# Full-row score matmuls, with zeros beside each head's K, in the first three units of an attention and mixture-of-experts kernel

## What was changed

In units 0 to 2, K of head h lies in a tile of its own in its 64 partitions, with zeros in the other 64; it is multiplied with all 128 rows of Q, and one triangle matmul of 128 rows takes the place of two of 64. K of these units is copied out of PSUM in two instructions of 64 partitions. The later units keep the earlier form. GpSimd clears the zeros at the start, and the tile of zeros for the routed list moves into the room of `hid`.

```diff
-        kT = sb("kT", [P, SETS, SEQ])
+        kz = sb("kz", [P, SETS, 2, SEQ])
...
+            for h in range(2):
+                nc.gpsimd.memset(kz[(1 - h) * HDIM:(2 - h) * HDIM, :, h, :], 0.0).then_inc(zeros, 1)
+                pool.wait_ge(zeros, h + 1)
...
+            def copy_qk(k, u, src):
+                s = u % SETS
+                if k == 0:
+                    nc.scalar.activation(qT[:, s, :], src, ACT.Copy).then_inc(qk_ready, 1)
+                elif u < WIDE:
+                    for h in range(2):
+                        d = slice(h * HDIM, (h + 1) * HDIM)
+                        ins = nc.scalar.activation(kz[d, s, h, :], src[d, :], ACT.Copy)
+                    ins.then_inc(qk_ready, 1)
+                else:
+                    if u < WIDE + SETS:
+                        act.wait_ge(zeros, 2)
+                    nc.scalar.activation(kz[:, s, 0, :], src, ACT.Copy).then_inc(qk_ready, 1)
...
-            def scores(h, s, i, at, lo, hi):
+            def scores(h, u, i, at, lo, hi):
+                s = u % SETS
+                if u < WIDE:
+                    return nc.tensor.matmul(ps[:, at + lo:at + hi], kz[:, s, h, P * i:P * (i + 1)], qT[:, s, P * i + lo:P * i + hi],
+                                            start=True, stop=lo > 0)
                 d = slice(h * HDIM, (h + 1) * HDIM)
-                return nc.tensor.matmul(ps[:, at + lo:at + hi], kT[d, s, P * i:P * (i + 1)], qT[d, s, P * i + lo:P * i + hi],
+                return nc.tensor.matmul(ps[:, at + lo:at + hi], kz[d, s, 0, P * i:P * (i + 1)], qT[d, s, P * i + lo:P * i + hi],
                                         start=True, stop=lo > 0)
...
-            def triangle(h, part, at):
+            def triangle(h, u, part, at):
+                if u < WIDE:
+                    return nc.tensor.matmul(ps[:, at:at + P], ident_bf[:, :], tri_bf[:, :], start=False, stop=True) if part == 0 else None
...
                 if k == 0:
                     pe.wait_ge(consts, 3)
                     pe.wait_ge(triangles, 4)
+                    pe.wait_ge(zeros, 2)
```

More of the change, by code:

```diff
@@ L42 @@
 LOAD_UNIT = 8
+WIDE = 3
 FINAL = 4
@@ L180, in program @@
         ones_bf = sb("ones_bf", [P, P], BF16)
-        zero_row = sb("zero_row", [P, EMB])
         gwT = sb("gwT", [P, EXPERTS])
@@ L219, in program @@
         vs = pair_buf
+        zero_row = hid[:, :, :].rearrange("p w c -> p (w c)")[:, 0:EMB]
         rt = shared[:, :, :].rearrange("p a c -> p (a c)").rearrange("p (k t e) -> p k t e", k=6, e=EXPERTS)
@@ L237, in program @@
         consts, zero_row_set, list_zero, triangles = sem("consts"), sem("zero_row_set"), sem("list_zero"), sem("triangles")
+        zeros = sem("zeros")
         dve_step, pool_step, chain_step = sem("dve_step"), sem("pool_step"), sem("chain_step")
@@ L528, in copy_first_xnT @@
                     nc.scalar.activation(xnT[:, g * BANK:(g + 1) * BANK], ps[:, (4 + g) * BANK:(5 + g) * BANK], ACT.Copy).then_inc(xnT_ready, 1)
+            def copy_qk(k, u, src):
[11 more added lines that the diff above has]
+                    nc.scalar.activation(kz[:, s, 0, :], src, ACT.Copy).then_inc(qk_ready, 1)
             def copy_first(k):
                 act.wait_ge(proj_ready, k + 1)
-                nc.scalar.activation((qT, kT)[k][:, 0, :], ps[:, 2 * k * BANK:(2 * k + 2) * BANK], ACT.Copy).then_inc(qk_ready, 1)
+                copy_qk(k, 0, ps[:, 2 * k * BANK:(2 * k + 2) * BANK])
             act.wait_ge(consts, 1)
@@ L547, in copy @@
                     act.wait_ge(proj_ready, 2 * idx + "QK".index(kind) + 1)
-                    nc.scalar.activation((qT, kT)["QK".index(kind)][:, idx % SETS, :], place(use), ACT.Copy).then_inc(qk_ready, 1)
+                    copy_qk("QK".index(kind), idx, place(use))
                 elif kind == "N":
@@ L693, in item @@
                     pe.wait_ge(triangles, 4)
-                s = u % SETS
+                    pe.wait_ge(zeros, 2)
                 if n < 2 * BIG:
@@ L698, in item @@
                     at2 = 2 * BANK * slot_of(("item", k + 1))
-                    scores(0, s, i, at, 0, BANK)
+                    scores(0, u, i, at, 0, BANK)
                     slot_free(("item", k + 1))
-                    scores(1, s, i, at2, 0, BANK)
+                    scores(1, u, i, at2, 0, BANK)
                     for part in range(2):
[L703 to L706, removed]
+                        triangle(0, u, part, at)
+                        triangle(1, u, part, at2)
+                    scores(0, u, i, at, BANK, width(i)).then_inc(scores_ready, 1)
+                    scores(1, u, i, at2, BANK, width(i)).then_inc(scores_ready, 1)
                 else:
+                    ins = None
                     for both in [ITEM[n][k:k + 2] for k in range(0, len(ITEM[n]), 2)]:
                         for h, i, off in both:
-                            scores(h, s, i, at + off, 0, width(i))
+                            scores(h, u, i, at + off, 0, width(i))
                         for part in range(2):
                             for h, i, off in both:
-                                ins = triangle(h, part, at + off)
+                                ins = triangle(h, u, part, at + off) or ins
                     ins.then_inc(scores_ready, 1)
```

## The computation

```python
xn = layernorm(x)                                   # x: (4, 1024, 128)
Q, K, D = (einsum('bse,ned->nbsd', xn, W) for W in (WQ, WK, WV_down))
scores = triu(einsum('nbsd,nbSd->nbsS', K, Q) / sqrt(64))
scores = where(scores == 0, float32.min, scores)
attn = softmax(scores, axis=-1)
v_down = einsum('nbss,nbsd->nbsd', attn, D)         # the diagonal of attn
s = xn + mean over heads of einsum('nbsd,nde->nbse', v_down, WV_up)
g = silu(experts(xn))                               # router, best 2 of 16, gate/up/down
out = x + s * g
```

## Where the time went without the edit

| | |
|---|---|
| time, median of 3 runs | 904.47 us (901.78 to 906.85) |
| profiled execution | 904.74 us, span 902.8 us, mean granted clock 0.946 |
| TensorE busy | 785.6 us, 87% |
| VectorE busy | 707.3 us, 78% |
| ScalarE busy | 686.9 us, 76% |
| GpSimd busy | 222.2 us, 25% |
| score matmuls, L678, 1,536 | 407.9 us, 543 ns each |
| triangle matmuls, L685, 1,024 | 168.2 us, 224 ns each |

### Profiler output for the unedited kernel

How to read it: one execution, slowest core, us unless ns; L and a number is a source line. 1 busy time by engine, 2 the same in 40 slices (tenths; PEclk the granted TensorE clock), 3 DMA queues, 4 the chain that set the end, 5 groups by cost and what they waited for, 6 DMA issues and landing times. The chain is left out here.

```text
span 902.8 us, 13636 instructions
## 1 busy us (share of the span) xinstructions
PE 785.6 (87%) x4289; PEld 443.0 (49%) x4290; DVE 707.3 (78%) x1636; ACT 686.9 (76%) x1387; POOL 222.2 (25%) x270
## 2 busy tenths in 40 slices
PE   3987678887899999999999999999998988898675
PEld 1553234433445565666466565554544444544353
DVE  6658788888788778778887987888888888879533
ACT  2778478989787887888778887888887988877611
POOL 5400397775100000000010000000062055533343
PEclk9988578989799999999999999999999999999888
DMA  9711012333122221232123222111121132222210
GB/s 322 214 48 47 1 48 88 101 100 111 48 71 59 83 77 42 71 94 72 70 48 95 71 71 71 48 52 44 60 60 47 48 82 72 82 78 69 78 33 27
DMA packets 117095, 67.74 MB, mean 75 GB/s; under 512 B 69408, under 2 KB 110368, under 8 KB 112672
## 3 DMA queue, kind: packets, MB, share of 16 engines
q1 hardware_dynamic: 112928, 58.47, 22.2%
q0 software_dynamic: 4096, 8.40, 3.3%
HBM read 16.52 MB, written 50.33 MB: 74 GB/s over the span
## 5 line engine op out<-in xcount | busy, mean ns | idle before, releaser
L678 PE MATMUL ps<-qT,kT 64*128 64x512 f32 (+3 forms) x1536 | 407.9, 543 | 40.5 <-DVE all_nmax L911 38.4
L619 ACT ACTIVATE ex<-masked,all_nmax 128x512 f32<-128x512 f32 (+7 forms) x512 | 391.4, 767 | 9.9 <-DVE all_nmax L911 4.8
L911 DVE CUSTOM_DVE_ANT_0 masked<-ps,zero_mark 128x512 f32<-128x512 f32 (+7 forms) x512 | 364.5, 752 | 5.0 <-DVE zero_mark L901 2.8
L678 PEld LDWEIGHTS ps<-qT,kT 64*128 64x128 f32 x1536 | 165.5, 194 | 158.4 <-DVE all_nmax L911 106.3
L601 ACT ACTIVATE copied_sc<-ps 128x1024 bf16<-128x1024 f32 (+1 forms) x192 | 162.0, 857 | 90.2 <-PE ps L678 78.1
L901 DVE TENSOR_SCALAR zero_mark<-ps 128x896 bf16<-128x896 f32 (+3 forms) x160 | 162.7, 1033 | 68.9 <-PE ps L678 58.3
L901 DVE TENSOR_SCALAR zero_mark<-copied_sc 128x1024 bf16<-128x1024 bf16 (+1 forms) x192 | 85.7, 446 | 67.5 <-ACT copied_sc L601 65.0
L459 POOL TENSOR_TENSOR all_diag<-all_diag,all_esum 128x128 f32<-128x128 f32 (+1 forms) x5 | 2.0, 403 | 454.1 <-DMA all_diag<-exps_dram 454.1
L619 ACT ACTIVATION_READ_ACCUMULATOR ex<-masked,all_nmax 128x1 f32 x512 | 97.5, 190 | 0.0
L685 PE MATMUL ps<-tri_bf,ident_bf 64*128 64x128 bf16 x512 | 84.3, 224 | 0.0
L685 PE MATMUL ps<-swapped_tri,swapped_ident 64*128 64x128 bf16 x512 | 83.9, 223 | 0.0
(11 more groups left out here) (116 smaller groups left out, 635.4 us busy)
## 6 DMA issues: line engine op xcount, KB each, us to landing
exps_dram<-ex SPq DMA_DIRECT2D x32, 1024.0 KB, 3.9
routed_dram<-zero_row SPq DMA_DIRECT2D x1, 5120.0 KB, 26.8
xg<-routed_dram SPq DMA_DIRECT2D x10, 512.0 KB, 4.0
expert_out_dram<-shared SPq DMA_DIRECT2D x10, 512.0 KB, 3.4
x_sb<-x_dram SPq DMA_DIRECT2D x4, 512.0 KB, 5.3
out_dram<-x_sb SPq DMA_DIRECT2D x8, 256.0 KB, 3.4
gate_up_sb<-gate_up_dram SPq DMA_DIRECT2D x1, 1536.0 KB, 8.1
down_sb<-down_dram SPq DMA_DIRECT2D x1, 1024.0 KB, 9.7
```

What stands on the lines that cost most here:

```text
L619: ins = nc.scalar.activation(ex[:, s, h * SEQ + P * i:(h + 1) * SEQ], masked[:, k % MASKED, off:off + width(i)], ACT.Exp, bias=all_nmax[:, ...
L678: return nc.tensor.matmul(ps[:, at + lo:at + hi], kT[d, s, P * i:P * (i + 1)], qT[d, s, P * i + lo:P * i + hi], start=True, stop=lo > 0)
L911: ins = nc.vector.tensor_tensor_reduce(out=masked[:, k % MASKED, off:off + width(i)], in0=place(("item", k), off, width(i)), in1=zero_mark ...
```

## A guess before measuring

The prediction took TensorE to set the pace in the first unit, with VectorE busy in the second and the third waiting for the router. 8 us of added cost less 5 us from the clock gave 3 us: 907.5 us, range 897 to 916.

## Timing with the edit

Run time went up by 1.6%.

The changed kernel took 918.64 us (median of 10 runs, 914.75 to 925.98), the kernel before, in runs beside it, 904.27 us (10 runs, 898.82 to 908.45): 1.0162 times as long, 95% interval 1.0127 to 1.0196. The prediction, 907.5 us in a range of 897 to 916 us, missed it. Every run of the whole kernels lies within 1.5% of the lowest of its kernel; six of the twelve runs of the cut kernels further down do not, so differences there are given without these six as well.

What follows compares the result with a forecast made beforehand.

Steps and rivals of the forecast that it cites:

- the price of a block: Scores, units 0 to 2: a 512-column block of both heads about 0.45 us dearer; nine blocks, 4 us a unit.
- the 7 us that the prediction's sum had for scores: Extra scores: 2.3 us by 44 us, 1.7 in the first unit's rest, about 1.5 each in second and third.
- its 1 us for the copy: First unit: K's second 64-row copy, about 1.02 us, stands directly ahead of logits and scores; 1 us in the sum.
- 5 us given back by the clock: First three units: doubled score time fills gaps, so the clock gives back half of 10 us at best.
- That two heads share the array: Score matmuls before: a pair's heads share the array; four 64-row matmuls take 1.08 us, four full-row ones 1.98 us.
- gets no shorter: Idle gap of 1.79 us ahead of the logits: it waits for ScalarE's copies, limiting what the clock gives back.
- the larger part: First unit, where TensorE sets the pace: 1 us copy, 2.3 and 1.7 us scores; later two units about 1.5 each.
- the triangles cost nothing more: Triangles, units 0 to 2: four half-row ones in two places become two full ones, gaining nothing.
- the zeros were made in time: Start of the kernel: GpSimd clears the zeros before K exists, which should be free.

## Review

### Why the prediction was wrong

**The main cause.** In the three changed units the score matmuls take the array one head after the other, where before the two heads shared it. With the scores and triangles put back into half rows and the rest of the change kept, the whole kernel fell from 918.64 to 909.15 us: some two thirds of the loss, 9.5 us by medians of 10 runs, and the runs of the two do not overlap (914.75 us the lowest, 911.96 us the highest). The second unit shows it at one clock: with K in two copies and the granted clock at 1.00 in both, it lasts 24.37 us with full rows and 20.88 us with half rows. The other third, 5.6 us against the 903.58 us of the kernel before in runs beside it, came with K's second copy and whatever else the change holds. With both kernels cut behind the first nine units, the change already lost 14.5 us by medians of 4 runs and 12.3 us from lowest to lowest: the loss arises there, though four runs are too few to size the two shares a second time.

**The step that failed: the price of a block.** The prediction took four records of 1.08 us and four of 1.98 us for two blocks of both heads, and so put a block at 0.45 us more and a unit at 4 us more. But every 32-bit matmul call is two records: 48 a unit for 24 calls. Four records are one block of both heads. The trace after has 1.94 us for it against 1.08, so 0.86 us a block, about 8 us a unit. Fifteen full-row calls of 512 columns, added to the kernel before ahead of its first item, left 30 records and took 13.05 us. With the 7 us that the prediction's sum had for scores doubled to 14 us, and its 1 us for the copy and 5 us given back by the clock kept, the sum would be 10 us more, some 914 us; with 5.6 us for the copies it would be 14.6 us, near the measured 14.4. That closeness is in part luck, as the 5 us from the clock were never measured apart, and the 8 us a unit is too high. In the second unit, at a clock of 1.00 in both forms, TensorE was busy 22.94 us in place of 17.50, 5.4 us more. Half-row heads do not always share the array: in that unit of the cut kernel with half rows one head's two records took 1.12 us from 67.65 us on, and the other head, which waited for VectorE to leave its slot, began only at 68.93 us.

By the Trainium skill, "FP8 and Floating Point Precision", section "TensorE Precision Notes", true FP32 makes four passes through the array. Taken at one column a cycle at 2.4 GHz, that is an estimate of 4 x 512 / 2.4 ns = 0.85 us a call; the trace agrees, 13.05 us for 15 calls being 0.87 us.

**That two heads share the array was read rightly.** At full clock one block goes from 1.08 to 1.94 us although it has as many records. By the Trainium skill, "TensorE: Matmul & The Clock Gate", section "Packing small matmuls — row/col tiling", small matmuls get a place in the array from where their operands start, and several run in it concurrently; the trace agrees with those two numbers.

**The copy was mis-sized too.** It was put at 1 us, for the first unit; the second copies in the next two units had no term. With two copies and half rows the kernel lost 5.6 us. A copy itself is 1.02 us as said, the two 2.05 us. But TensorE's idle gap ahead of the first logits grew from 0.24 to 1.27 us in the cut kernels, and the one ahead of the third group of logits, where the copy of the second unit's K stands ahead of the one waited for, from 1.25 to 3.02 us. In all eleven profiles this second gap is 2.41 to 3.02 us where the second unit's K is copied in two, and 1.25 to 1.79 us where it is copied in one. In the cut kernel with half rows the lag rose from 0.6 to 4.0 us there: the gap, and logits at half clock behind it (3.57 us in place of 1.93). The half clock is not a fixed price, as behind a gap of 2.46 us two other executions kept those logits at 1.93 us. The prediction saw that the gap "gets no shorter"; it did not price what a longer one does. That the copies alone make the 5.6 us is argued from these waits, not shown: the clears of zeros and the moved tile of zeros stayed in that kernel and were not taken away alone. The clears ended by 8 us, long before the first copy of K at 23.8 us.

**What the clock gave back.** It rose as hoped in the second unit, from 0.85 to 1.00. That unit still grew, from 22.34 to 24.37 us: TensorE, busy 22.94 us of it, passed VectorE's 20.80 us and became the limit. In the first unit the clock stayed where it had been, 0.91 before and 0.89 after. In the third it rose from 0.68 to 0.81, but that unit took 33.8 to 37.4 us in the executions with half rows and 35.3 to 36.8 us with full rows, so that no gain can be read there.

**Where the loss is not.** It is not the first unit's alone, where the prediction had the larger part: full rows and two copies in the first unit alone took 907.66 us, 4.1 us over the 903.58 us of before, with an interval from nothing to 6 us; in the second and third alone they took 911.8 us, 8.2 us over. And the 6 us that the profiled execution lost in units 27 and 28 need not be the change's, since the kernels cut behind unit 8 already differ by nearly the whole amount. Unit 27 took 28.2 us in that execution, 29.9 us in a kernel that had no full rows and only 13 us of added work at its start, and 23.3 us in the kernel before; no run switched this late loss off.

**Right:** the triangles cost nothing more (0.11 us from the first triangle record to the next scores, 28.28 to 28.39 us before, 29.51 to 29.62 after), and the zeros were made in time (by 8 us).

### What to carry to other kernels

Before records are counted as matmuls, divide the count of a group by the calls in the source: a 32-bit call here leaves two records, and a price per block is off by two if that is missed. Giving up two half-height matmuls that share the array costs time where TensorE sets the pace or comes to set it; here a higher granted clock did not pay for it, and the kernel with the higher mean clock was the slower one (0.954 against 0.946). When one profiled execution shows only half of the loss, cut both kernels at the same place and time the parts, with enough runs: within one cut kernel four runs differed by as much as 8.7 us.

### What the hardware showed beside

The granted clock can fall behind a gap of little more than a microsecond on TensorE, and need not. In the profiles of six kernels with K's second copy in the first unit the gap ahead of the first logits was 1.26 to 1.27 us, and in four of them the mean granted clock from 26 to 32 us was 0.72 to 0.74. In the five with one copy the gap was 0.24 us, and the clock there 1.00 in every one. Why two of the six kept it at 1.00 stays open. What such a low stretch costs in the end stays open too: in the cut kernel with half rows TensorE was 2.3 us late at 39 us, and 0.6 us late at 44 us, as the cut kernel before had a low stretch of its own in between, 0.60 from 38 to 42 us.
